# Normalized rows made again from the plain rows on GpSimd, in place of a store and a reload

**Profiler page.** One profiled execution on the slowest core, in us unless ns is written; L12 is line 12 of the kernel. 1 busy time (PEld: TensorE's weight loads), 2 busy tenths in 40 slices (PEclk: granted clock), 3 DMA queues, 4 the chain that ended last, 5 costly groups with the idle time before them and its releaser, 6 DMA issues.

```text
span 1843.0 us, 34813 instructions
## 1 busy us (share of the span) xinstructions
PE 1569.6 (85%) x12086; PEld 1176.8 (64%) x12086; DVE 1254.5 (68%) x3122; ACT 1042.0 (57%) x2242; POOL 577.5 (31%) x760
## 2 busy tenths in 40 slices
PE   5758641288999999998999999989999999999996
PEld 3324431277898988897988898855555555555553
DVE  6746545271466675756575757688888888898985
ACT  2435220022655555554554555388888888888873
POOL 1342336451111101111111111033354654536556
PEclk9878765589999999999999999999999999999998
DMA  6463436687799999899999987999989999998991
GB/s 215 166 192 117 145 108 200 199 187 265 248 336 339 322 326 369 284 329 399 381 366 348 357 295 253 329 300 332 297 276 313 310 285 326 289 328 288 298 315 46
DMA packets 216528, 510.49 MB, mean 277 GB/s; under 512 B 27457, under 2 KB 74049, under 8 KB 211873
## 3 DMA queue, kind: packets, MB, share of 16 engines
q1 hardware_dynamic: 191392, 410.53, 68.7%
q0 software_dynamic: 23808, 93.54, 14.4%
q10 hardware_dynamic: 1152, 4.19, 0.6%
HBM read 435.11 MB, written 195.82 MB: 342 GB/s over the span
## 4 chain that ended last, share of the span: by engine, by line
PE 57%; DVE 7%; DMA 6%; ACT 5%; issue 5%; SPq 1%; another core or an unknown queue 0%; POOLq 0%; DVEq 0%; ACTq 0%; POOL 0%
PE up L1072 12%; PE dn L1084 11%; PE rl L1052 11%; PE pt L1468 10%; PE cx L1481 5%; PE sc L1460 5%; DMA scratch_rel<-rel_out 3%; DVE rel_out L1000 3%; DVE probsT L1353 2%; ACT square L1310 2%; DMA rows<-scratch_sorted 2%; PE wo_ps L1503 1%; DMA late_by_head<-scratch_parts 1%; PE wo_ps L1506 1%; ACT probsT L1317 1%
## 5 line engine op out<-in xcount | busy, mean ns | idle before, releaser
L1000 DVE TENSOR_TENSOR rel_out<-rl,square 128x1024 f32<-128x1024 f32 x256 | 402.4, 1574 | 233.5 <-PE rl L1052 205.8
L977 ACT COPY square<-rl 128x1024 f32<-128x1024 f32 x256 | 259.3, 1016 | 276.6 <-DVE rel_out L1000 192.8
L1310 ACT ACTIVATE square<-square,row_least 128x512 f32<-128x512 f32 x512 | 365.6, 717 | 24.4 <-DVE row_least L1345 23.7
L1345 DVE CUSTOM_DVE_ANT_1 square<-sc,square 128x512 f32<-128x512 f32 x512 | 338.6, 686 | 57.5 <-issue 54.0
L1468 PE MATMUL pt<-ident,square 128*128 128x128 f32 x2048 | 322.6, 281 | 35.8 <-ACT probsT L1317 29.2
L1468 PEld LDWEIGHTS pt<-ident,square 128*128 128x128 f32 x2048 | 249.5, 145 | 119.2 <-DVE probsT L1353 36.1
L1072 PE MATMUL up<-rowsT,w_b 128*128 128x128 f32 x2272 | 315.4, 286 | 8.8 <-DVE rowsT L1006 7.0
L1084 PE MATMUL dn<-w_b,hid 128*128 128x256 f32 x1136 | 298.2, 391 | 0.0
L1072 PEld LDWEIGHTS up<-rowsT,w_b 128*128 128x128 f32 x2272 | 282.6, 197 | 10.9 <-DVE rowsT L1006 10.4
L986 ACT ACTIVATE hid<-up,w_b 128x128 f32<-128x128 f32 x568 | 162.4, 371 | 139.3 <-PE up L1072 139.2
L1460 PE MATMUL sc<-late_by_head 96*128 96x512 bf16 x512 | 203.5, 398 | 9.3 <-DVE row_least L1345 7.2
(11 more groups left out here) (197 smaller groups left out, 1684.5 us busy)
## 6 DMA issues: line engine op xcount, KB each, us to landing
scratch_rel<-rel_out SPq DMA_DIRECT2D x256, 512.0 KB, 5.1
square<-scratch_rel SPq DMA_DIRECT2D x256, 512.0 KB
w_b<-in_w POOLq DMA_DIRECT2D x71, 1152.0 KB
w_b<-in_w POOLq DMA_DIRECT2D x71, 1028.0 KB
krows_sb<-scratch_stack SPq DMA_DIRECT2D x128, 192.0 KB, 4.6
krows_sb<-scratch_stack SPq DMA_DIRECT2D x128, 128.0 KB, 4.7
scratch_parts<-part SPq DMA_DIRECT2D x96, 128.0 KB
late_by_head<-scratch_parts SPq DMA_DIRECT2D x64, 192.0 KB
```

Of the source, the lines that this page charges most:

```text
L977: nc.scalar.copy(dst, src).then_inc(s_kc, 1)
L1000: nc.vector.tensor_tensor(out[n % SRING][:], rl[r][:].rearrange("p a (b s) -> p (a b) s", s=TILE), square(tile)[:, u * UN:(u + 1) * UN], A ...
L1310: nc.scalar.activation(sm[j][:, i], sm[j][:, i], ACT.Exp, bias=least[:, j, i:i + 1], scale=-1.0, accum_out=es[:, g // 2 % 2, i, 2 * j + g ...
L1345: nc.vector.tensor_tensor_reduce(sm[j][:, i].rearrange("p (c s) -> p c s", c=LT), sc[i % 2][:].rearrange("p (c s) -> p c s", c=LT), rq[j][ ...
```

**Starting point.**

| | before |
|---|---|
| median of 3 runs | 1834.99 us |
| profiled execution, own time | 1844.55 us |
| its span | 1843.0 us |
| PE, DVE, ACT, POOL busy in the span | 85%, 68%, 57%, 31% |
| PE share of the chain that ended last | 57% |
| DMA traffic | 510.49 MB, mean 277 GB/s |
| reload of xn (L1282) | 8 issues, 5.3 to 8.7 us to landing |
| `add_rest` (L1380), one of 16 | 691 ns |
| `tensor_scalar` with two per-row operands on GpSimd (L1256), one of 28 | 1212 ns for 128x256 f32 |

**Computes.**

```python
x = L0_attn_hidden_states                       # (8, 512, 256) f32
xn = _layernorm(x, axis=-1)                     # (x - mean) / sqrt(var + 1e-5)
# attention on xn: 16 heads of 16, relative positions, softmax
q, k, v = heads(xn @ Wq + bq), heads(xn @ Wk + bk), heads(xn @ Wv + bv)
scores = (q @ k.T + rel_q + rel_k) / sqrt(16)
ctx = softmax(scores) @ v
h = ctx @ Wo + bo + xn                          # xn is wanted again here
s = layer_norm(h, eps=1e-12) * ln_gamma + ln_beta
# experts on xn: layer norms, a mixing product, 8 experts, the best 2 of each row
g = silu(_L0_ffn_ref(xn, ...))
out = x + s * g
```

**Change tried.** The means and the reciprocal roots of the first normalization, 128x32 floats each, stay on chip. xn is neither stored in the first stage nor reloaded in the attention. GpSimd makes the four row tiles of a batch out of the reloaded x, in a new function `center`, placed behind the first `spread` of a batch, and `add_rest` waits for all four.

```diff
@@ project @@
-        s_xs = [sem(f"xn_stored{i}") for i in range(B)]
...
-            def store_xn(b):
-                sp.wait_ge(s_xn, b + 1)
-                sp.dma_start(t["xn"][b * S:(b + 1) * S].rearrange("(p t) e -> p t e", t=ST), xn[:, b * ST:(b + 1) * ST]).then_inc(s_xs[b], 16)
-
-            store_xn(0)
-            store_xn(1)
...
-                if b + 2 < B:
-                    store_xn(b + 2)
             sp.wait_ge(s_ahead, 16 * 4)
-            for b in range(B):
-                sp.wait_ge(s_xs[b], 16)
...
                 nc.vector.memset(spare[:], 0.0).then_inc(s_xn, 1)
+                if half == 1:
+                    step.did(nc.vector.tensor_copy(means[:, p * PAIR:(p + 1) * PAIR], mv[:, :, 0]))
+                    step.did(nc.vector.tensor_copy(invs[:, p * PAIR:(p + 1) * PAIR], y[:, 0:PAIR]))
@@ attention, gpsimd @@
             def reload(b):
                 after(pool, s_hh, 2 * b)
-                pool.dma_start(xo[:], t["xn"][b * S:(b + 1) * S].rearrange("(p t) e -> p t e", t=ST)).then_inc(s_xo, 16)
                 pool.dma_start(xx[:], t["x"][b * S:(b + 1) * S].rearrange("(p t) e -> p t e", t=ST)).then_inc(s_xx, 16)
+
+            def center(b):
+                pool.wait_ge(s_xx, (b + 1) * 16)
+                for i in range(ST):
+                    n = b * ST + i
+                    nc.gpsimd.tensor_scalar(xo[:, i], xx[:, i], means[:, n:n + 1], invs[:, n:n + 1],
+                                            ALU.subtract, ALU.mult).then_inc(s_xo, 1)
...
                 if b:
                     reload(b - 1)
                 spread(2 * b + 1)
+                if b:
+                    center(b - 1)
                 add_experts(b, 0)
...
             reload(B - 1)
+            center(B - 1)
             prepare(B - 1)
@@ attention, vector @@
                 if half == 0:
-                    dve.wait_ge(s_xo, (b + 1) * 16)
+                    dve.wait_ge(s_xo, (b + 1) * ST)
                     after(dve, s_norm, b * ST)
```

More of the change, by code:

```diff
@@ L133, in project @@
         cvec, bo = keep["cvec"], keep["bo"]
+        means, invs = keep["means"], keep["invs"]
         bqk = sb("bqk_sb", [P, 4])
@@ L1154, in attention @@
         s_pre, s_fin, s_end = sem("last_prepared"), sem("last_finished"), sem("last_stored")
-        s_xo, s_xx, s_out = sem("xn_reloaded"), sem("x_reloaded"), sem("out_stored")
+        s_xo, s_xx, s_out = sem("xn_ready"), sem("x_reloaded"), sem("out_stored")
         s_ax = [sem(f"x1_reloaded{i}") for i in range(2)]
@@ L1546, in program @@
             "pair_w": sb("pair_w", [P, TOPK, NT]),
+            "means": sb("x_means", [P, NT]),
+            "invs": sb("x_invs", [P, NT]),
             "bo": sb("bo_all", [P, E]),
@@ L1635 @@
     for name, shape, dt in (("parts", (2 * PARTS, D, BH, S), BF16), ("stack", (LT, 2 * PARTS, D, TILE, BH), BF16),
-                            ("xn", (B * S, E), F32), ("va", (B * S, E), F32), ("x1", (B * S, E), F32),
+                            ("va", (B * S, E), F32), ("x1", (B * S, E), F32),
                             ("sorted", (ROWS, E), F32), ("ysorted", (NBLK * TB, E), F32),
```

**After the run.** New time over old: 1.0092, so slower.

The changed kernel takes 1853.56 us, the median of 6 runs (1844.19 to 1855.54), against 1835.24 us (1831.22 to 1836.03, also 6 runs) before. The ratio is 1.0092 with a 95% interval of 1.0069 to 1.0115, so it is slower by 0.7% to 1.2%. The profiled execution took 1854.65 us.

A forecast was written before the change was run, and what follows sets the result against it. The prediction took most of the attention to be paced by TensorE, with VectorE close behind. It summed 1835 + 11 (stalls let through) + 1 (the end) - 4 (less traffic) = 1843 us, range 1832 to 1855 us.

The forecast's parts named there:

- That VectorE would wait for the rows, and for how long: Before `add_rest` in the attention: VectorE stalls about 16 us in six middle batches and 7.4 us in the last.
- That TensorE would hide about half of it: In the attention: TensorE's buffered scores hide part of VectorE's 23 us of stalls, letting 11 us through.
- The last batch: Last batch of the attention: `add_rest` waits from 1775.07 until 1782.5, a stall of 7.4 us.
- The traffic: Removed stores and reloads of 0.5 MB: 1 us back in the first stage, 3 us in the attention.
- GpSimd's own work: At the kernel's end: `center` adds 4.8 us before the preparation, 1 to 2 us more, partly hidden; counted 1 us.
- The way to the other side: Attention paced by transfers: up to 14 us back against some 5 us of stalls, near 1826 us; faster by over 0.2%: 0.12.
- The direction: Whole kernel: slower by over 0.2%, chance 0.70; within 0.2%, chance 0.18.

**Why the kernel became slower, and by more than was forecast.**

The main cause is the place of the new GpSimd work in front of a wait of VectorE. In each batch GpSimd first waits for the attention's values to land and spreads them, and only then makes the normalized rows of the batch before, which takes 4.84 us. VectorE needs these rows for the first half of its sum at about the same time. It stood idle for 3.2 to 4.1 us in six batches, where it had been 0.87 us, and for 7.67 us in the last. With the same work put ahead of the values' spreading, where GpSimd had been waiting 12 to 15 us for a transfer anyway (31 us in the second batch), the kernel took 1834.6 us in place of 1853.6 us. By the ratios that is 0.83% of the time before or 15 us, good to 6 us, and the middle waits were back at 0.86 us.

The account by timed pairs is: no store and no reload of the normalized rows, 0.40% or 7 us gained; the making of the rows on GpSimd with nothing waiting in the middle batches, 0.49% or 9 us lost; its place behind the spreading, 0.83% or 15 us lost. Together that is 0.92%, 17 us, of the 1835.2 us before. The first number is good to 4 us, the others to 5 or 6.

Point by point:

- **That VectorE would wait for the rows, and for how long, was right.** The forecast took the end of the spreading, 4.83 us from the row of another two-operand GpSimd step, and the time of VectorE's sum, and came to 16 us in the six middle batches and 7.4 us in the last. The new idle time is 15.8 and 7.7 us.
- **That TensorE would hide about half of it was wrong, and it made the forecast some 4 us too low.** 11 of 23 us were let through. By the timed runs 15 us came through for 23.5 us of new idle time, though these alone are too wide to part 15 from 11; in the trace TensorE's seven stops make 16.9 us (9.7 in the middle batches, 7.2 in the last). In the middle batches nearly all came through: with the middle waits alone removed the kernel took 1836.0 us, and 15 us came back; and with the last wait removed first, a further 0.69% or 13 us came back with the middle ones, for 15.8 us of idle time. TensorE's scores ahead carried it only 1.0 us: in the fifth batch VectorE's new idle time was 3.2 us (4.10 less 0.87) and TensorE stood for 2.21 us. The rest of the 13 to 15 us came mainly after the stops: from the second batch's sum to the seventh's the trace is 11.8 us longer than with the rows made early, of which TensorE was idle for 9.2 and busy for 2.6, with the same products to make. In the fifth batch the granted clock was then 0.57, and four transposes took 1.06 us in place of 0.60. With the rows made early the matching stretch was at 1.00.
- **The last batch was given too much in the reading of the traces, and perhaps in the forecast.** Its 7.67 us wait is the longest, yet with it alone removed 2.6 us came back by the ratios (6 us by the medians), and with it alone kept the kernel took 1836.0 us against 1834.6 us without it. That kernel's trace still shows 6.1 us of it. Between nothing and 6 us is what these runs say.
- **The traffic was sized too small.** 4 us were counted, 1 of them ahead of the attention; 7 us were measured with no rows made at all (that kernel leaves xn out of its sum), and 6 us with the rows made early. Some of the gain lies ahead of the attention: TensorE began its first expert product at 355.3 to 358.6 us in the three traces with the traffic and at 351.8 to 354.0 us in the five without it. Beside the late waits the same 8.4 MB were worth 16 us, good to 10 us, perhaps in part because with them five of the six middle waits grew to 4.7 to 5.3 us.
- **GpSimd's own work was missed as a cost outside the waits, and this is the largest miss of the sum.** 1 us was counted, for the end. Made early, with nothing waiting in the middle batches, the rows still cost 8 to 9 us. The traces with and without this work differ by 4.1 us in all and place 3 us of the 9: 1.4 us ahead of the last batch's sum and 1.4 us at the last sum, which waited 4.53 us for the rows in place of 3.71 us for TensorE. The rest stays open, and so does why GpSimd's work would cost it. VectorE's score step took 686 ns with the rows made behind the spreading, ahead of it and not at all, so slower VectorE instructions are not what the rows show. The Trainium skill, GPSIMD Engine Reference, 1. Specifications, says that GpSimd shares its SBUF interfaces with VectorE, with contention for some VectorE forms; in the step named, no trace here shows it.
- **The way to the other side did not come.** That path had the transfers pace the attention, with 14 us back for the traffic and 5 us of stalls let through. The traffic was worth about half, and the stalls three times that.

The time forecast was 1843 us, with a range to 1855 us; it came to 1853.6 us. The direction held, and so did the mechanism of the main cost, VectorE's wait behind the late values. The share that would be hidden, the worth of the traffic and the price of the extra work did not. With the measured terms the sum is 1835 + 15 + 9 - 7 = 1852 us: two terms were 4 and 8 us too low, and the traffic's 3 us went the other way. The time lies only 1.4 us inside the upper end of the range, and it is in part luck that it does.

**What to carry to other kernels.**

Work given to an engine that looks idle lands at a place in that engine's order: find the wait ahead of it and the reader behind it, and put it where the engine waits for something that comes later than the work's own input. Here the same 4.84 us a batch cost 15 us more behind a late transfer than ahead of it. Even ahead of it the work was not free: it cost 8 to 9 us, as much as the removed traffic gave back. Where two engines pass small buffers to and fro as here, count a stall of a few microseconds nearly in full: the buffers hid 1.0 us of each middle one, and TensorE's clock came back slower after some. A longer wait in one trace is no measure of its price; removing it alone and timing that is.

**What the runs showed of the hardware.**

A stop of TensorE of only 2.2 us, between stretches at granted clock 1.00, was followed by a stretch of 4 us at 0.57. It did not come each time: in matching windows of the six middle batches the clock was 0.57 in the fifth and 0.62 in the second, and 1.00 in the other four, where TensorE had stopped for 1.3 to 1.8 us; in the second it had been 1.3 us too. The length of the stop does not settle it: with the last batch's wait alone removed, a stop of 1.70 us in the seventh batch was followed by 4 us at 0.61 and one of 2.01 us in the sixth by 4 us at 1.00, and with the traffic put back one of 3.10 us was followed by a stretch at 1.00. So the price of such a wait is not the same each time.
